# Full attention: one float32 copy of the probabilities and float32 products with the values in tiles of 64 columns

### Which function is being tuned?

```python
xn = ln_w * (x - mean) / jnp.sqrt(var + 1e-05) + ln_b
q = xn @ Wq
k, v = jnp.split(xn @ Wkv, 2, axis=-1)
q, k, v = (to_heads(q), to_heads(k), to_heads(v))        # 16 heads of 64
q = _rmsnorm(q, q_gamma, scale)
k = _rmsnorm(k, k_gamma, scale)
dots = jnp.einsum('bhid,bhjd->bhij', q, k)
attn = jax.nn.softmax(dots, axis=-1)
out = jnp.einsum('bhij,bhjd->bhid', attn, v)
out = out.transpose(0, 2, 1, 3).reshape(b, s, h * dh)
return out @ Wo
```

### What was edited?

Both stored parts of the probabilities become one float32 tile. ScalarE copies the transposed banks 0 and 2 to it, VectorE banks 1 and 3, so each transpose bank has one engine that empties it. The values are copied once as float32 by GpSimd. Each step of 128 keys is one float32 matmul with 64 weight columns; even steps write PSUM rows 0 to 63 and odd steps rows 64 to 127, and the output projection adds the two halves as before. What a transpose, a maximum or a product waits for changes with it.

```diff
@@ -1354,9 +1354,8 @@
         gam = sb("gam", [P, 2, H + 1])
         lnv = sb("lnv", [P, 2])
         pr = [sb(f"pr{i}", [P, T]) for i in range(2)]
-        v2 = sb("v2", [P, NT, 2, 2, DH], F32R)
-        p_hi = [sb(f"p_hi{i}", [P, NT, QG, P], F32R) for i in range(2)]
-        p_lo = [sb(f"p_lo{i}", [P, NT, QG, P], F32R) for i in range(2)]
+        vals = sb("vals", [P, NT, P])
+        pT = [sb(f"pT{i}", [P, NT, QG, P]) for i in range(2)]
         mx = sb("mx", [P, 2, NKB])
         nm = sb("nm", [P, 2])
         rs = sb("rs", [P, 4, QG, NKB])
...
@@ -1495,9 +1494,8 @@
                   start=False, stop=True).then_inc(s_ps.sem, 1)
 
     def transpose_probabilities(pe, head, i, b):
-        n = unit(head, i) * NKB + b
-        exp_sb.wait(pe, n + 1)
-        p_lo_sb.wait(pe, n - 1)
+        exp_sb.wait(pe, unit(head, i) * NKB + b + 1)
+        (pT_even, pT_odd)[b % 2].wait(pe, unit(head, i) * 2 + b // 2)
         for k in range(KB):
             last = pe.transpose(ps[:, PT_BANK + b % 2, k * P:(k + 1) * P],
                                 pr[i % 2][:, (KB * b + k) * P:(KB * b + k + 1) * P], ident[:])
@@ -1507,14 +1505,14 @@
 
         if b == 0:
             c_sb.wait(pe, head * NGR + g)
-        p_lo_sb.wait(pe, unit(head, QG * g + QG - 1) * NKB + b + 1)
+        for side, stored in enumerate((pT_even, pT_odd)):
+            if b % 2 == side:
+                stored.wait(pe, unit(head, QG * g + QG - 1) * 2 + b // 2 + 1)
         for k in (0, 1) if part_of_bank == 0 else (2, 3):
-            t = KB * b + k
-            for part in (p_hi[g % 2], p_lo[g % 2]):
-                last = pe.matmul(ps[:, C_BANK, 0:QG * P], v2[:, t, h2].rearrange("p r c -> p (r c)"),
-                                 part[:, t].rearrange("p a b -> p (a b)"),
-                                 start=(t == 0 and part is p_hi[g % 2]),
-                                 stop=(t == NT - 1 and part is p_lo[g % 2]))
+            t, rows = KB * b + k, slice(DH * (k % 2), DH * (k % 2) + DH)
+            last = pe.matmul(ps[rows, C_BANK, 0:QG * P], vals[:, t, DH * h2:DH * h2 + DH],
+                             pT[g % 2][:, t].rearrange("p a b -> p (a b)"),
+                             start=(t < 2), stop=(t >= NT - 2), skip_group_check=True)
         if part_of_bank:
             last.then_inc(pv_kt.sem, 1)
 
...
@@ -1634,13 +1632,13 @@
         act.activation((q2, k_hi)[u][:, 512 * b:512 * b + 512], ps[:, b, :], ACT.Copy,
                        scale=gain(u, head)).then_inc(hi_sb.sem, 1)
 
-    def high_parts(act, head, i, b):
+    def store_even(act, head, i, b):
         g = i // QG
         pT_ps.wait(act, unit(head, i) * NKB + b + 1)
         pv_kt.wait(act, (head * NGR + g - 2) * NKB + b + 1)
-        act.activation(p_hi[g % 2][:, KB * b:KB * b + KB, i % QG, :],
-                       ps[:, PT_BANK + b % 2, :].rearrange("p (a c) -> p a c", c=P), ACT.Copy) \
-            .then_inc(p_hi_sb.sem, 1)
+        act.activation(pT[g % 2][:, KB * b:KB * b + KB, i % QG, :],
+                       ps[:, PT_BANK, :].rearrange("p (a c) -> p a c", c=P), ACT.Copy) \
+            .then_inc(pT_even.sem, 1)
 
     def store_result(act, head, g):
         pv_kt.wait(act, (head * NGR + g) * NKB + NKB)
@@ -1659,16 +1657,11 @@
                                bias=nm[:, i % 2:i % 2 + 1],
                                accum_out=rs[:, i // QG % 4, i % QG, b:b + 1]).then_inc(exp_sb.sem, 1)
 
-            def high_before(b):
-                if i:
-                    high_parts(act, head, i - 1, b)
-
             if i == NT:
 
-                high_before(2)
+                store_even(act, head, i - 1, 2)
                 high_of(act, head + 1, 1, 0)
                 high_of(act, head + 1, 1, 1)
-                high_before(3)
                 store_result(act, head, NGR - 2)
                 high_of(act, head + 1, 1, 2)
                 high_of(act, head + 1, 1, 3)
@@ -1676,31 +1669,24 @@
                 continue
             exponentials(0)
             exponentials(1)
-            high_before(2)
+            if i:
+                store_even(act, head, i - 1, 2)
             if g is not None:
                 store_result(act, head, g)
             exponentials(2)
-            high_before(3)
             if tiles:
                 copy_tile(act, pair + 1, tiles[0], 1)
             exponentials(3)
-            if i == 0 and h2 == 0:
-
-                pv_kt.wait(act, head * NGR * NKB)
-                qkv_sb.wait(act, pair * NT + NT)
-                act.activation(v2[:, :, :, 0, :], qkv[:, :, 2 * P:].rearrange("p t (h c) -> p t h c", c=DH),
-                               ACT.Copy).then_inc(v_hi.sem, 1)
-            high_parts(act, head, i, 0)
+            store_even(act, head, i, 0)
             if tiles:
                 copy_tile(act, pair + 1, tiles[1], 1)
-            high_parts(act, head, i, 1)
             if i == NT - 1:
                 for b in range(NKB):
                     high_of(act, head + 1, 0, b)
 
 
     def vector(v):
-        for s in (ss_sb, lo_sb, sq_sums, bank_max, neg_max, p_lo_sb, rsum, rrec, y_sb):
+        for s in (ss_sb, lo_sb, sq_sums, bank_max, neg_max, pT_odd, rsum, rrec, y_sb):
             s.start(v)
         v.wait_ge(x_ready, 1)
 
@@ -1753,12 +1739,12 @@
         v.scalar_tensor_tensor(lo[rows, cols], ps[rows, b, :], gain(u, head, rows), hi[rows, cols].bitcast(F32),
                                ALU.mult, ALU.subtract).then_inc(lo_sb.sem, 1)
 
-    def low_parts(v, head, i, b):
-        p_hi_sb.wait(v, unit(head, i) * NKB + b + 1)
-        where = (slice(None), slice(KB * b, KB * b + KB), i % QG)
+    def store_odd(v, head, i, b):
         g = i // QG
-        v.tensor_tensor(p_lo[g % 2][where], ps[:, PT_BANK + b % 2, :].rearrange("p (a c) -> p a c", c=P),
-                        p_hi[g % 2][where].bitcast(F32), ALU.subtract).then_inc(p_lo_sb.sem, 1)
+        pT_ps.wait(v, unit(head, i) * NKB + b + 1)
+        pv_kt.wait(v, (head * NGR + g - 2) * NKB + b + 1)
+        v.tensor_copy(pT[g % 2][:, KB * b:KB * b + KB, i % QG, :],
+                      ps[:, PT_BANK + 1, :].rearrange("p (a c) -> p a c", c=P)).then_inc(pT_odd.sem, 1)
 
     def maximum(v, head, i, b):
         s_ps.wait(v, unit(head, i) * NKB + b + 1)
@@ -1789,20 +1775,18 @@
         for i in range(NT + 1):
             g = result_group(i)
             if i == NT:
-                low_parts(v, head, i - 1, 2)
                 low_of(v, head + 1, 1, 0)
                 low_of(v, head + 1, 1, 1)
-                low_parts(v, head, i - 1, 3)
+                store_odd(v, head, i - 1, 3)
                 low_of(v, head + 1, 1, 2)
                 low_of(v, head + 1, 1, 3)
                 continue
             for b in range(NKB):
                 if i + 1 < NT:
                     maximum(v, head, i + 1, b)
-                if i and b in (1, 2):
-                    low_parts(v, head, i - 1, b + 1)
-            low_parts(v, head, i, 0)
-            low_parts(v, head, i, 1)
+                if i and b == 2:
+                    store_odd(v, head, i - 1, 3)
+            store_odd(v, head, i, 1)
             if i == NT - 1:
                 for b in range(NKB):
                     low_of(v, head + 1, 0, b)
...
@@ -1827,9 +1811,10 @@
         norms(pool, 0)
         normalise(pool, 0, 0)
         with pool.Fori(0, HP) as pair:
-            v_hi.wait(pool, pair + 1)
-            pool.tensor_tensor(v2[:, :, :, 1, :], qkv[:, :, 2 * P:].rearrange("p t (h c) -> p t h c", c=DH),
-                               v2[:, :, :, 0, :].bitcast(F32), ALU.subtract).then_inc(v_lo.sem, 1)
+            pv_kt.wait(pool, pair * 2 * NGR * NKB)
+            qkv_sb.wait(pool, pair * NT + NT)
+            settle(pool)
+            pool.tensor_copy(vals[:], qkv[:, :, 2 * P:]).then_inc(vals_sb.sem, 1)
 
             normalise(pool, 2 * pair + 1, 1)
             norms(pool, pair + 1)
```

More of the change, by code:

```diff
@@ L1394, in build_full_attention @@
     s_ps, pT_ps, pv_kt, o_ps = Count("s_ps"), Count("pT_ps", 2 * NKB), Count("pv", 2 * NKB), Count("o_ps", 2)
-    qkv_sb, v_hi, hi_sb = Count("qkv_sb"), Count("v_hi"), Count("hi_sb")
-    exp_sb, p_hi_sb, c_sb = Count("exp", 2 * NKB), Count("p_hi"), Count("c_sb", 1)
+    qkv_sb, hi_sb = Count("qkv_sb"), Count("hi_sb")
+    exp_sb, pT_even, c_sb = Count("exp", 2 * NKB), Count("pT_even"), Count("c_sb", 1)
     ss_sb, lo_sb, sq_sums = Count("ss"), Count("lo_sb"), Count("sq_sums")
-    bank_max, neg_max, p_lo_sb = Count("bank_max"), Count("neg_max"), Count("p_lo", 2)
+    bank_max, neg_max, pT_odd = Count("bank_max"), Count("neg_max"), Count("pT_odd")
     rsum, rrec, y_sb = Count("rsum"), Count("rrec"), Count("y", QG)
-    v_lo, squared, rinv_sb, qk_sb = Count("v_lo"), Count("squared"), Count("rinv"), Count("qk")
+    vals_sb, squared, rinv_sb, qk_sb = Count("vals"), Count("squared"), Count("rinv"), Count("qk")
     def sync(sp):
@@ L1554, in tensor_head @@
             if h2 == 0 and i == 3:
-                v_lo.wait(pe, pair + 1)
+                vals_sb.wait(pe, pair + 1)
```

(6 more changed lines are left out.)

### What did one profiled run look like?

The page is one execution under the profiler, slowest core; times in us unless marked ns, Lnnn a source line. Parts: engine busy times, 40 slices in busy tenths (PEclk is TensorE's granted clock), DMA queues, the critical chain, the costliest instruction groups (busy, mean ns, idle before and its releaser), DMA issues. The chain is left out here.

```text
span 6521.8 us, 142043 instructions
## 1 busy us (share of the span) xinstructions
PE 5578.1 (86%) x49788; PEld 3877.4 (59%) x49788; DVE 5012.8 (77%) x6239; ACT 3769.5 (58%) x6856; POOL 3423.8 (52%) x2170
## 2 busy tenths in 40 slices
PE   3688888888888868998998999986888888888888
PEld 1455555555555546777777777764555555555555
DVE  4677777777777776887887888886778877778777
ACT  2455545554455536777777777763555555555554
POOL 1667667766666752210210211125777777777777
PEclk7899999999999989999999999998999999999999
DMA  1122121212212120000000000001221222121212
GB/s 37 46 51 65 45 60 50 65 50 56 51 49 67 49 52 2 2 3 2 3 3 1 3 3 1 1 18 55 51 68 45 67 51 65 48 68 49 64 51 61
DMA packets 184952, 257.28 MB, mean 39 GB/s; under 512 B 54984, under 2 KB 79940, under 8 KB 182468
## 3 DMA queue, kind: packets, MB, share of 16 engines
q1 hardware_dynamic: 184516, 251.14, 14.9%
HBM read 44.44 MB, written 1.05 MB: 7 GB/s over the span
## 5 line engine op out<-in xcount | busy, mean ns | idle before, releaser
L1116 DVE TENSOR_TENSOR f_prod<-ps,f_tab 128x2048 f32<-128x2048 f32 x394 | 901.4, 2288 | 459.7 <-ACT f_sq L948 448.5
L758 PE MATMUL ps<-f_wqkv,f_xs 128*128 128x512 f32 x2360 | 1186.8, 627 | 61.5 <-issue 38.1
L1284 POOL TENSOR_TENSOR f_stat<-f_stat,minus_half 128x16 f32<-128x16 f32 x394 | 1154.2, 2929 | 32.8
L1275 POOL TENSOR_TENSOR f_qk<-f_prod 128x512 f32<-128x512 f32 x394 | 504.0, 1279 | 764.5 <-DVE f_prod L1116 592.2
L1128 DVE TENSOR_TENSOR f_qk<-f_qk,f_stat 128x1024 f32<-128x1024 f32 x392 | 706.9, 1813 | 190.0 <-POOL f_stat L1284 188.5
L1765 DVE TENSOR_REDUCE b_mx<-ps 128x1 f32<-128x512 f32 x1028 | 685.6, 688 | 200.0 <-PE ps L1494 193.8
L1641 ACT ACTIVATE b_p_hi<-ps 128x512 fp32r<-128x512 f32 x1024 | 614.3, 600 | 285.0 <-PE ps L1502 273.1
L1760 DVE TENSOR_TENSOR b_p_lo<-ps,b_p_hi 128x512 fp32r<-128x512 f32 x1024 | 684.7, 683 | 53.1 <-ACT b_p_hi L1641 50.5
L1844 POOL TENSOR_TENSOR b_both<-b_qkv 128x1024 f32<-128x1024 f32 x36 | 68.2, 1894 | 1243.5 <-ACT b_qkv L1626 1243.5
L1502 PE MATMUL ps<-ident,b_pr 128*128 128x128 f32 x4096 | 639.0, 279 | 86.2 <-DVE b_p_lo L1760 64.8
L948 ACT ACTIVATE f_sq<-ps 128x1024 f32<-128x1024 f32 x394 | 404.0, 1025 | 521.8 <-PE ps L758 521.8
(11 more groups left out here) (195 smaller groups left out, 11252.0 us busy)
## 6 DMA issues: line engine op xcount, KB each, us to landing
f_vbd<-f_vtok SPq DMA_DIRECT2D x1176, 128.0 KB, 2.3
f_vbd<-f_vtok SPq DMA_DIRECT2D x784, 64.0 KB, 2.0
f_wqkv<-in_Wqkv SPq DMA_DIRECT2D x14, 1536.0 KB, 8.1
f_wo<-in_Wo SPq DMA_DIRECT2D x12, 512.0 KB, 4.0
f_tabs<-in_tabs SPq DMA_DIRECT2D x2, 2048.0 KB
f_w<-in_W SPq DMA_DIRECT2D x12, 341.0 KB, 3.0
f_w<-in_W SPq DMA_DIRECT2D x24, 64.0 KB
b_w<-in_b_Wkv SPq DMA_DIRECT2D x18, 64.0 KB, 2.0
```

The costliest lines, as they stand in the source:

```text
L758: last = pe.matmul(dst[:, 512 * half:512 * half + 512], xs[:, j * P:(j + 1) * P], w, start=True, stop=True)
L1116: v.tensor_tensor(prod[u][:], src.unsqueeze(2).broadcast_to([P, H, 2, DH]), tab[j % 2][:, u].unsqueeze(1).broadcast_to([P, H, 2, DH]), ALU ...
L1284: pool.tensor_tensor(st, st, minus_half[:, 0:H], ALU.pow).then_inc(rinv.sem, 1)
```

### How fast was the old version?

| | |
|---|---|
| median of 3 runs | 6517.33 us (6517.31 to 6531.7) |
| profiled execution, span | 6521.8 us |
| busy in the whole span | TensorE 86%, VectorE 77%, ScalarE 58%, GpSimd 52% |
| full attention, 3000 to 3200 us: busy | TensorE 190.84, VectorE 167.67, ScalarE 153.16, GpSimd 25.38 us |
| granted TensorE clock there | 1.00 of full speed |
| mean granted clock of the span | 0.944 |

### Did it help?

Change in run time: +3.1%.

The changed kernel took 6733.56 us (median of 4 runs, 6719.24 to 6742.01), the kernel before 6524.51 us beside it: ratio 1.0312, 95% interval 1.0291 to 1.0332. It is 3.1% slower; I had forecast 6,405 us, 1.7% faster.

What follows compares the result with a forecast made beforehand. TensorE, busy about 95%, was taken to set the attention's pace; with value products costing the same, 256 units each saving 0.43 us of its idle time gave 110 us off, hence 6,405 us, range 6,350 to 6,465.

Steps and rivals of the forecast that it cites:

- The values cost TensorE the same as before: Full attention, products with the values: 16 records a unit at about 0.12 us each, unchanged within 0.1 us a unit.
- one link of the chain from transpose to free bank: Full attention, emptying of transpose banks: one step fewer before a bank is free, so TensorE waits less before transposes.
- credited with 0.43 us a unit: Full attention: TensorE idle time saved after some returns as waits for exponentials; 256 units make 110 us.
- The 0.55 us that stood behind the credit: Full attention: TensorE's idle time taken as 0.55 us a unit, before some returns as waits for the exponentials.
- the restart behind each wait: Full attention: TensorE's restart after waiting for a bank, counted within the 0.55 us a unit; no size of its own.
- If the tiles do not overlap, about 6,870 us: Full attention, strongest opposing case: a step costs 0.48 instead of 0.24 us, adding 1.9 us a unit; slower given 0.09.

### Why was the prediction wrong?

**The main causes, with their numbers.** The kernel became 208 us slower between the two profiled executions. 118.3 us of that lie in the second window stack, whose code did not change: the new attention makes TensorE's instruction stream 32 instructions shorter, and the loop behind it came to stand where its code is fetched anew on every turn (215 code packets in that stack, 8 before). With 32 empty instructions put back the stack fell from 2,254.0 to 2,135.9 us (before: 2,135.7) and the kernel from 6733.6 to 6605.5 us; with 166 of them in the old kernel the old stack rose to 2,278.1 us. The other 92.5 us lie in the attention: the float32 products in tiles of 64 columns cost 121.5 us more than the old fp32r products, and the single copy gave 29.0 us back. The part ahead of the attention took 2.8 us less.

**"The values cost TensorE the same as before", plus or minus 0.1 us a unit: the step that failed in the attention.** That two column tiles share the time was right: a record costs 0.108 us, against 0.120 for the old fp32r records. Missing was a term for the ends of each group. Between transposes and scores, which use the full array, a group of tile products has 0.353 us of fixed time where the full array has 0.104 (fp32r) or 0.11 (float32, measured with the products on the full array, groups of 12). I read the overlap from one run of 64 small records in 1.95 us, which shows no separate charge for its ends; the attention has groups of 4 to 16 records, two or three a unit. With the products back on the full array as fp32r (the one rounded copy multiplied twice, the low part left out) and all else of the change kept, the attention fell from 2,062.9 to 1,941.4 us. The Trainium skill, TensorEngine Tiling (Array Packing), section Key Properties, says that changing the tiling mode drains TensorE. The traces agree, with about 0.25 us for a group's way in and out together; the page gives no figure.

**What goes is the subtraction and "one link of the chain from transpose to free bank", credited with 0.43 us a unit: given too much.** On the full array the single copy was worth 29.0 us, 0.11 us a unit, against 110 us forecast. The wait ahead of the transposes stayed at 0.35 us a unit (0.34 before). I counted the length of the chain and not its place in VectorE's order: the copy of bank 3 stands behind the third maximum, as the subtraction did, and that maximum waits for scores that TensorE has just made. With that one copy put behind the second maximum the attention fell from 2,062.9 to 1,942.3 us, although the tiles stayed. That is 0.47 us a unit, about what I had credited; the change as made did not free it. The 0.55 us that stood behind the credit were more than the 0.34 us of idle time in the rows, and "the restart behind each wait" had no row behind it; part of the difference is that a matmul's record runs on while the next could begin, so that one such wait in the changed kernel counted as 0.57 us of idle time where 0.74 us were lost from start to start.

**What was left out: everything behind the attention.** I took the other stages as fixed. This term stood at nothing, without a reason given. The profile before had a sign: the two window stacks have the same loop, yet a turn took 90.6 us in the first and 84.5 us in the second, and of the code packets outside the attention 198 lay in or ahead of the first and 8 in the second. The second stack's speed was a matter of where its loop stood, and a change of length ahead of it could end that.

**How a fetch costs 5 us a turn.** In the changed kernel's second stack TensorE waits 3.2 us on average at a turn's start for nothing that the profile shows (70.9 us in 22 pauses), and behind the pause its granted clock is at 1.2 GHz for a while, so that four records of 512 columns took 3.58 us and not 1.88. Together a turn grew from 84.5 to 89.6 us. The Trainium skill, Runtime: NRT & Kernel Launch, section Instruction fetch mechanics, says that TensorE's instruction memory holds 2,048 instructions and is refilled in blocks of 256, and that a taken branch to a target outside the current window of two pages has to wait for a fetch. The traces agree with the block and the stall: the packets are of 16 kB (3.18 MB in 194), about nine for each turn, and shifts of 32 and of 166 instructions switch the fetches off and on. They do not agree with a window of only two pages, since 23 turns in a row of a loop of about 1,650 instructions loaded no code at all. With the page's 256 such a loop touches seven or eight blocks, by where it starts; that this is the very difference is an estimate from that figure and the count of instructions, and no run bisected it. It would not explain either why the first stack's loop, at its one place, ran two of 23 turns without the fetches.

**If the tiles do not overlap, about 6,870 us: not what happened.** The time did rise, but the tiles do overlap: on the full array the same float32 products cost 0.216 us a record and not 0.108, and the kernel took 6981.2 us.

**What stays open.** With the copy first, TensorE still waits for the exponentials (53.0 us in 1,600). Full-array products together with the earlier copy were not tried. The 0.12 us a unit that the tiles cost beside the ends of their groups are not traced.

### What carries over to other kernels?

Price a tile shape by the group, not by the record: a fixed charge for going in and out (here about 0.25 us) has to be earned by the records between two changes of shape. When an eviction gets cheaper but its place in the engine's order stays, ask what the instruction ahead of it waits for; moving one copy was worth 120.6 us here, and removing a whole pass 29.0 us. And after any change compare the stages that were not touched: a loop of about 1,650 TensorE instructions gained or lost 5 to 6 us a turn by the length of the code ahead of it, and a few empty instructions test that. The code packets of each stage, counted in a profile, show it too.

### What did the runs show of the hardware?

- The same loop of about 1,650 TensorE instructions took 84.5 us or 89.6 to 90.7 us a turn, by a shift of 32 or 166 instructions; code packets from 4500 to 6500 us: 5 or 8 in the fast place, 194 in the slow one of the changed kernel. TensorE therefore keeps at least a loop of that size when it stands well. In the first stack, at one place, 21 of 23 turns loaded 8 to 10 packets, and two none or one; those two took 85 us.
- After a pause of 3.1 us the granted clock was at its lower level, and the next four records of 512 columns took 3.58 us; without the pause 1.88 us.
- Float32 matmuls of 256 columns: 0.216 us between records on the full array, 0.108 us with two tiles of 64 columns in turn. Going into such tiles and out of them cost 0.25 us more than staying on the full array, as fp32r (groups of 4 and 12) or as float32 (groups of 12). A group of 4 float32 records took 0.785 us in tiles and 0.788 us on the full array.
